# DLRM tower: 16-bit id halves, dense features loaded transposed, and tables loaded in two parts

**Profiler page.** The page is one execution under the profiler, slowest core; times in us unless marked ns, Lnnn a source line. Parts: engine busy times, 40 slices in busy tenths (PEclk is TensorE's granted clock), DMA queues, the critical chain, the costliest instruction groups (busy, mean ns, idle before and its releaser), DMA issues.

```text
span 401.5 us, 8866 instructions
## 1 busy us (share of the span) xinstructions
PE 357.1 (89%) x3104; PEld 352.2 (88%) x3104; DVE 232.8 (58%) x798; ACT 145.6 (36%) x300; POOL 274.0 (68%) x279
## 2 busy tenths in 40 slices
PE   0068368799999999999999999999999999999997
PEld 0067357799999999999999999999999999999986
DVE  0458445579850985369543985098527963493143
ACT  1043112641435225521544144522552154315522
POOL 2778777587777777777777777777777777773000
PEclk9998656999999999999999999999999999999999
DMA  4557864475236634464435523653455463831230
GB/s 115 196 166 125 222 181 122 78 133 151 67 90 110 155 79 98 69 161 117 86 70 150 137 58 86 124 150 70 98 85 147 110 93 67 162 89 33 37 73 1
DMA packets 54058, 43.77 MB, mean 109 GB/s; under 512 B 33374, under 2 KB 47958, under 8 KB 54042
## 3 DMA queue, kind: packets, MB, share of 16 engines
q1 hardware_dynamic: 44948, 24.18, 29.9%
q0 software_dynamic: 8704, 17.84, 16.6%
q10 hardware_dynamic: 390, 1.54, 1.0%
HBM read 37.78 MB, written 5.76 MB: 108 GB/s over the span
## 4 chain that ended last, share of the span: by engine, by line
PE 76%; DMA 15%; DVE 4%; SPq 2%; issue 1%; ACT 1%; DVEq 0%
PE lookup L652 29%; PE gram L688 24%; PE lookup L670 7%; DMA raw<-tbl 7%; DMA hot_ids_i<-hot_ids 7%; PE mlp L712 4%; PE mlp L713 4%; PE mlp L714 4%; DVE hot L515 2%; PE mlp L783 1%; DMA pair_products<-stage 1%; DVE hot_ids_h L501 1%; DMA inter<-pair_products 1%; SPq L295 1%; SPq L303 1%
## 5 line engine op out<-in xcount | busy, mean ns | idle before, releaser
L381 POOL DMA_INDIRECT rows<-tbl,idx x272 | 273.2, 1004 | 91.6 <-issue 84.5
L652 PE MATMUL lookup<-hot,table_high 125*128 125x256 f32 x576 | 151.8, 301 | 35.9 <-DVE table_low L522 22.3
L652 PEld LDWEIGHTS lookup<-hot,table_high 125*128 125x128 f32 x576 | 116.4, 202 | 38.5 <-issue 33.4
L652 PE MATMUL lookup<-hot,table_low 125*128 125x256 f32 x576 | 147.6, 294 | 0.0
L515 DVE TENSOR_SCALAR hot<-hot_ids_h 128x256 fp32r<-128x256 f16 x576 | 131.6, 301 | 1.6
L652 PEld LDWEIGHTS lookup<-hot,table_low 125*128 125x128 f32 x576 | 117.0, 203 | 0.0
L688 PE MATMUL gram<-emb 128*108 128x104 f32 x1024 | 100.0, 258 | 1.6 <-DVE emb L270 1.0
L688 PEld LDWEIGHTS gram<-emb 128*108 128x108 f32 x1024 | 98.8, 175 | 2.3 <-DVE emb L270 1.5
L427 ACT COPY stage<-gram 108x416 f32<-108x416 f32 x128 | 64.7, 505 | 36.1 <-PE gram L688 35.8
L270 DVE COPY emb<-lookup 128x512 f32<-128x512 f32 (+1 forms) x48 | 28.2, 598 | 74.7 <-PE lookup L670 55.5
L267 ACT COPY emb<-lookup 128x256 f32<-128x256 f32 x72 | 26.8, 373 | 115.3 <-PE lookup L652 111.7
(11 more groups left out here) (72 smaller groups left out, 277.3 us busy)
## 6 DMA issues: line engine op xcount, KB each, us to landing
pair_products<-stage SPq DMA_DIRECT2D x28, 175.5 KB
rows<-tbl,idx POOLq DMA_INDIRECT x272, 2.6
hot_ids_i<-hot_ids SPq DMA_DIRECT2D x8, 512.0 KB
hot_ids_i<-hot_ids SPq DMA_DIRECT2D x8, 384.0 KB
raw<-tbl SPq DMA_DIRECT2D x6, 500.0 KB
hot_ids_i<-hot_ids SPq DMA_DIRECT2D x8, 256.0 KB
inter<-pair_products SPq DMA_DIRECT2D x16, 117.0 KB
raw<-tbl ACTq DMA_DIRECT2D x3, 500.0 KB
```

What stands on the lines that cost most here:

```text
L381: nc.gpsimd.indirect_dma_start(rows[h][:, (1 + n) * EMBED:(2 + n) * EMBED], None, tables[f], bass.IndirectOffsetOnAxis(idx[:, tile, f:f + ...
L652: last = nc.tensor.matmul(lookup[fill % LOOKUP_BANKS][:, 0:SLAB], part[t][:, k * EMBED:(k + 1) * EMBED], hot[t % HOT_BUFFERS][0:ROW_PARTS, ...
```

**Starting point.**

| | before |
|---|---|
| median of 3 | 402.83 us (400.4 to 406.47) |
| the profiled execution's own time | 403.32 us |
| span of that execution | 401.5 us |
| TensorE busy (PE) | 357.1 us, 89% |
| VectorE busy (DVE) | 232.8 us, 58% |
| ScalarE busy (ACT) | 145.6 us, 36% |
| GpSimd busy (POOL) | 274.0 us, 68% |
| mean DMA rate | 109 GB/s, 43.77 MB |
| share of the chain that ended last | PE 76%, DMA 15%, DVE 4% |

**Computes.**

```python
e = jnp.stack([tbl_f[ids[:, f]] for f in range(26)], axis=1)         # 2048 x 26 x 128
combined = jnp.concatenate([dense[:, None, :], e], axis=1)
inter = jnp.einsum('bfd,bgd->bfg', combined, combined)
iu, ju = jnp.triu_indices(27, k=1)
z = jnp.concatenate([dense, inter[:, iu, ju]], axis=1)
h = jnp.concatenate([z, dense], axis=1)                               # 2048 x 607
h = jnp.maximum(h @ W_top1 + b_top1, 0.0)                             # 607 x 512
h = jnp.maximum(h @ W_top2 + b_top2, 0.0)                             # 512 x 256
y = h @ W_top3                                                        # 256 x 1
```

**Patch.**

- The nine rows of ids come from the host as the low 16 bits of each id, one array per slab; they load straight into `hot_ids`, one slot for each of the nine tables, with a semaphore per part. The conversion to 16-bit floats, its buffer and the wait of the queue for it are gone. The comparison reads int16 ids and takes the row number of a chunk from a column of float32 (`row_of_chunk`), where it took a constant.
- The dense features come transposed from the host, one load of 128x256 per slab; ScalarE copies them into `emb`, and the high and low parts are made from the loaded tile. TensorE transposes 17 blocks per tile where it transposed 18; gathered features move up by one place in their banks.
- Each of the nine tables is loaded by two DMAs, of 112 and of 13 partitions. ScalarE's queue issues tables 1, 3, 5 and 7, the sync queue 0, 2, 4, 6 and 8.
- The ids of the gathers load as the first tile's and then all the others; at the start all id parts are issued ahead of table 4.
- The order of lookups and transposes (`FILLS`) is the same.

```diff
@@ -30,10 +30,11 @@
 ROW_CHUNKS = ROWS // ROW_PARTS
+EVEN_PARTS = 112
 ONE_HOT_TABLES = [f for f, v in enumerate(VOCAB) if v == ROWS][:ONE_HOT]
...
 GATHERED = len(GATHER_TABLES)
-SLOTS = 1 + GATHERED
+SLOTS = GATHERED
@@ -227,9 +228,8 @@
         columns_loaded = sem("columns_loaded")
-        hot_ids_loaded = sem("hot_ids_loaded")
-        hot_ids_converted = sem("hot_ids_converted")
-        first_row_made = sem("first_row_made")
+        hot_ids_loaded = [sem(f"hot_ids_loaded{i}") for i in range(len(ID_PARTS))]
+        rows_of_chunks_made = sem("rows_of_chunks_made")
         ident_zeroed = sem("ident_zeroed")
@@ -264,35 +264,37 @@
             if h == "hot":
-                return copy(emb[:, :, :, SLOTS + b, :].rearrange("p h q j -> p (h q) j"),
+                return copy(emb[:, :, :, 1 + SLOTS + b, :].rearrange("p h q j -> p (h q) j"),
                             bank[:, 0:SLAB].rearrange("p (q j) -> p q j", j=GROUP))
             n = min(PER_BANK, SLOTS - b * PER_BANK)
-            return copy(emb[:, h, :, b * PER_BANK:b * PER_BANK + n, :].rearrange("p q f j -> p f q j"),
+            return copy(emb[:, h, :, 1 + b * PER_BANK:1 + b * PER_BANK + n, :].rearrange("p q f j -> p f q j"),
                         bank[:, 0:n * TILE].rearrange("p (f q j) -> p f q j", f=n, j=GROUP))
...
         def load_table(queue, t):
-            queue.dma_start(raw[t], tables[ONE_HOT_TABLES[t]].rearrange("(p k) d -> p (k d)", k=ROW_CHUNKS)
-                            ).then_inc(raw_loaded[t], 16)
+
+            src = tables[ONE_HOT_TABLES[t]].rearrange("(p k) d -> p (k d)", k=ROW_CHUNKS)
+            for part in (slice(0, EVEN_PARTS), slice(EVEN_PARTS, ROW_PARTS)):
+                queue.dma_start(raw[t][part, :], src[part, :]).then_inc(raw_loaded[t], 16)
...
         def _(sp):
-            def load_dense(slab, h):
-                src = dense[bass.ds(total(slab, SLAB, h * TILE), TILE), :]
+            def load_dense(slab):
                 if not is_first(slab):
-                    sp.wait_ge(lookup_filled, total(later(slab, -1), LOOKUP_FILLS, tile_fill(h, 0) + 1))
-                sp.dma_start(rows[h][:, 0:EMBED], src).then_inc(dense_loaded[h], 16)
+                    sp.wait_ge(dense_copied, total(slab, 1))
+                    sp.wait_ge(dense_placed, total(slab, 1))
+                sp.dma_start(dense_t[:, :], dense_by_slab[slab[1]]).then_inc(dense_loaded, 16)
...
                 lo, hi = ID_PARTS[part]
-                src = hot_ids[lo:hi, bass.ds(total(slab, SLAB), SLAB)].partition_broadcast(128)
-                if not (is_first(slab) and part == 0):
-
-                    sp.wait_ge(hot_ids_converted, total(slab, len(ID_PARTS), part))
-                sp.dma_start(hot_ids_i[:, 0:hi - lo, :], src).then_inc(hot_ids_loaded, 16)
+                if not is_first(slab):
+
+                    sp.wait_ge(hot_made, total(later(slab, -1), 2 * ONE_HOT, 2 * hi))
+                sp.dma_start(hot_ids[:, lo:hi, :], ids16[slab[1], lo:hi, :].partition_broadcast(128)
+                             ).then_inc(hot_ids_loaded[part], 16)
@@ -329,27 +331,22 @@
                 if not is_last(slab):
-                    load_dense(later(slab, 1), 0)
-                    load_hot_ids(later(slab, 1), 0)
-                    load_hot_ids(later(slab, 1), 1)
-                    load_dense(later(slab, 1), 1)
-                    load_hot_ids(later(slab, 1), 2)
+                    for part in range(len(ID_PARTS)):
+                        load_hot_ids(later(slab, 1), part)
+                    load_dense(later(slab, 1))
                 bounce(slab)
-            sp.dma_start(idx[:, 0:SLAB_TILES, :], ids[0:SLAB, :].rearrange("(n p) f -> p n f", p=TILE)
-                         ).then_inc(idx_loaded, 16)
+            sp.dma_start(idx[:, 0, :], ids[0:TILE, :]).then_inc(idx_loaded, 16)
             load_hot_ids(FIRST, 0)
             load_table(sp, 0)
-            load_dense(FIRST, 0)
+            load_hot_ids(FIRST, 1)
             load_table(sp, 2)
-            load_hot_ids(FIRST, 1)
-            load_dense(FIRST, 1)
+            load_hot_ids(FIRST, 2)
+            sp.dma_start(idx[:, 1:, :], ids[TILE:, :].rearrange("(n p) f -> p n f", p=TILE)).then_inc(later_idx_loaded, 16)
             load_table(sp, 4)
-            sp.dma_start(idx[:, SLAB_TILES:, :], ids[SLAB:, :].rearrange("(n p) f -> p n f", p=TILE)
-                         ).then_inc(later_idx_loaded, 16)
-            load_hot_ids(FIRST, 2)
-            for t in range(6, ONE_HOT):
-                load_table(sp, t)
+            load_dense(FIRST)
+            load_table(sp, 6)
+            load_table(sp, 8)
             sp.dma_start(w1p.rearrange("p (c n) -> p c n", c=PAIR_CHUNKS),
@@ -370,7 +367,7 @@
                     pool.wait_ge(idx_loaded, 16)
-                elif slab == 1 and h == 0:
+                elif tile == 1:
                     pool.wait_ge(later_idx_loaded, 16)
@@ -379,12 +376,12 @@
                     nc.gpsimd.indirect_dma_start(
-                        rows[h][:, (1 + n) * EMBED:(2 + n) * EMBED], None, tables[f],
+                        rows[h][:, n * EMBED:(n + 1) * EMBED], None, tables[f],
                         bass.IndirectOffsetOnAxis(idx[:, tile, f:f + 1], axis=0)).then_inc(
-                        gathered[h][(1 + n) // PER_BANK], 16)
-
-            nc.gpsimd.iota(first_row[:, :], pattern=[[1, 1]], base=0, channel_multiplier=ROW_CHUNKS,
-                           allow_small_or_imprecise_dtypes=True).then_inc(first_row_made, 1)
+                        gathered[h][n // PER_BANK], 16)
+
+            nc.gpsimd.iota(row_of_chunk[:, :], pattern=[[1, ROW_CHUNKS]], base=0, channel_multiplier=ROW_CHUNKS,
+                           allow_small_or_imprecise_dtypes=True).then_inc(rows_of_chunks_made, 1)
             nc.gpsimd.memset(ident[:, :], 0.0).then_inc(ident_zeroed, 1)
@@ -419,6 +416,14 @@
+            def place_dense(slab):
+
+
+                act.wait_ge(dense_loaded, total(slab, 16, 16))
+                act.wait_ge(lookup_filled, total(slab, LOOKUP_FILLS, 1))
+                nc.scalar.copy(emb[:, :, :, 0, :].rearrange("p h q j -> p (h q) j"),
+                               dense_t[:, :].rearrange("p (q j) -> p q j", j=GROUP)).then_inc(dense_placed, 1)
+
             def gram_evacuate(slab, h):
@@ -427,7 +432,7 @@
             def split_high(t):
-                act.wait_ge(raw_loaded[t], 16)
+                act.wait_ge(raw_loaded[t], 32)
                 nc.scalar.copy(table_high[t][:, :], raw[t]).then_inc(high_split, 1)
@@ -440,6 +445,8 @@
                     kind, t = FILLS[fill]
+                    if fill == tile_fill(0, 0):
+                        place_dense(slab)
                     if is_first(slab) and kind == "hot" and t + SPLIT_AHEAD < ONE_HOT:
@@ -466,7 +473,7 @@
-            for t in (1, 3, 5):
+            for t in range(1, ONE_HOT, 2):
                 load_table(act, t)
@@ -483,27 +490,16 @@
                         dve.wait_ge(lookup_filled, total(slab, LOOKUP_FILLS, fill + 1))
-                        if fill in (tile_fill(0, 0), tile_fill(1, 0)) and not is_first(slab):
-
-                            dve.wait_ge(dense_copied, total(slab, 1))
                         copy_lookup(nc.vector.tensor_copy, fill).then_inc(vector_emptied, 1)
...
-            def convert_hot_ids(slab, part):
-                dve.wait_ge(hot_ids_loaded, total(slab, len(ID_PARTS) * 16, 16 * (part + 1)))
-                if not is_first(slab):
-
-                    dve.wait_ge(hot_made, total(later(slab, -1), 2 * ONE_HOT, 2 * ID_PARTS[part][1]))
-
-                lo, hi = ID_PARTS[part]
-                nc.vector.tensor_scalar(hot_ids_h[:, lo:hi, :], hot_ids_i[:, 0:hi - lo, :], first_row[:, 0:1], None,
-                                        ALU.subtract).then_inc(hot_ids_converted, 1)
-                dve.wait_ge(hot_ids_converted, total(slab, len(ID_PARTS), part + 1))
-
             def make_hot(slab, t):
+                for part, (lo, _) in enumerate(ID_PARTS):
+                    if t == lo:
+                        dve.wait_ge(hot_ids_loaded[part], total(slab, 16, 16))
                 for k in range(ROW_CHUNKS):
@@ -512,8 +508,8 @@
                             dve.wait_ge(lookup_filled, total(later(slab, -back), LOOKUP_FILLS, hot_fill(prev) + 1))
-                    last = nc.vector.tensor_scalar(hot[t % HOT_BUFFERS][:, k, :], hot_ids_h[:, t, :],
-                                                   float(k), None, ALU.is_equal)
+                    last = nc.vector.tensor_scalar(hot[t % HOT_BUFFERS][:, k, :], hot_ids[:, t, :],
+                                                   row_of_chunk[:, k:k + 1], None, ALU.is_equal)
                     if k % HALF == HALF - 1:
@@ -561,14 +557,11 @@
             def copy_dense(slab):
-
-
-                dve.wait_ge(vector_emptied, total(slab, emptied(LOOKUP_FILLS - 1, True), emptied(tile_fill(1, 0), True)))
-
+                dve.wait_ge(dense_loaded, total(slab, 16, 16))
```

(39 more changed lines are left out.)

**Estimate beforehand.** The prediction took loads, then gathers, to bind the first slab and TensorE from 70 us on. Its sum was 402.8 - 21 (first slab) - 2 (transposes) + 3 = 383 us; it predicted 382, 8 times in 10 between 373 and 393.

**Effect.** The kernel after takes 414.5 us (median of 4, 413.4 to 415.4) against 403.1 us before (400.4 to 406.5): ratio 1.031, 95% interval 1.025 to 1.036. It is slower.

A forecast was written before the change was run, and what follows sets the result against it.

The forecast's parts named there:

- 21 us saved in the first slab: First slab: tables issued early, so the pair products start near 46 us, 21 us earlier than at 67.3 us.
- 2 us of transposes: All slabs: sixteen of 288 transposes fall away, two a slab at 0.135 us each, saving 2 us.
- From 70 us on little changes: After the first slab: TensorE binds, busy 42.6 of 45 us at full clock, so little changes there.
- The rival: Lookups: column comparison on int16 costs 0.4 us, 3 to 5 us a slab, end near 405 us; within 2% 0.06, slower 0.03.
- 2.5 us of TensorE for a table: Rival's yardstick: a table's eight comparisons at 0.4 us take 3.2 us against TensorE's 2.5 us.
- The loads: First slab: bound by its loads before; after the change the last table lands at 30 to 40 us.
- every table was issued in the first few microseconds: Start: without the conversion's wait in the queue, every table is issued in the first few microseconds.
- 28 to 30: First slab: gathers, nine per 10 us, begun by about 8 us; the first tile's 17th lands near 28 to 30 us.
- VectorE's chain: First slab: 72 comparisons at 0.23 us and nine splits, about as long as TensorE's 15 us.
- TensorE's 15 us: First slab, behind the 17th gather: six lookups of 16 matmuls at 0.156 us, 15 us.
- The clock dipped: First slab: if TensorE still starves a little and its clock dips, 2 to 4 us of the saving are lost.
- the 46 us of the forecast: First slab: the first pair products start near 46 us, where they started at 67.3 us before.

**Why the prediction was wrong.**

The forecast was 382 us: 21 us saved in the first slab, 2 us of transposes, little change after. It came out at 414.5 us. The main cause is the operand of the comparison. VectorE compares the ids with a per-partition column of float32 row numbers where it used a constant, and a comparison of 128x256 goes from 0.23 to 0.31 us. With the column alone put into the kernel before, it took 429.2 us instead of 404.5; with the constant put back into the kernel after, it took 395.6 instead of 414.5. That is 19 of the 32 us by which the forecast missed; the rest is not the column's, since even with the constant the kernel lay 3 us above the range of the forecast, 373 to 393 us.

- **"From 70 us on little changes" is the step that failed.** It was read from TensorE's share (42.6 of 45 us), and the dearer comparison went into the sum at nothing, although VectorE, busy 27 us of 43.5 in a slab, has slack only on average. The comparisons are not spread over the slab. Before, eight of them took 1.8 us against 1.9 to 2.0 us for the sixteen matmuls that use them; at 2.5 us VectorE sets the pace of the lookups. The lookup matmuls spread from 18.5 to 20.9 us in a slab, and the slab from 43.5 to 46.1 us. Over the whole kernel that was +17.2 us from the first pair products to those of the last slab.
- **The rival was named and priced, with far too small a chance.** The prediction had a comparison at 0.4 us with a column, 3 to 5 us a slab and an end near 405 us; it gave 6% to a time within 2% and 3% to a slower one. The size was 0.31 us and 2.6 us a slab; the end lay higher because the first slab gave 7.5 us and not 21. It set the comparisons against 2.5 us of TensorE for a table, which it had taken from a stretch of the first slab (6.88 us for 44 matmuls); at full pace the sixteen matmuls take 1.9 to 2.0 us. Against 2.5 us, a comparison of 0.31 us would have cost nothing; against 1.9 to 2.0 us anything above about 0.25 us costs. Nothing in the trace before had a comparison against a column (only the conversion read one, on other shapes), so its duration was unknown, and 576 of them stood beside the path with one or two tenths of a microsecond of room per table.
- **int16 is not the cause.** With the ids kept as int16 and a constant, the kernel before took 404.7 us against 404.5.
- **How the cost comes about.** The starts in the traces, comparison to comparison: with a constant 0.20 us, but about 0.33 for the one that runs when a gather on GpSimd ends; with a column 0.26 and about 0.47. Gathers start every 1.25 us, and with a column every fourth comparison meets one: (3 x 0.26 + 0.47) / 4 = 0.31 us. Both terms grew, the bare one by 0.06 us and the collision by some 0.07 to 0.08. With 6 of 17 gathers left out of the second tile of each slab but the first, the kernel after took 408.1 us, and in the two slabs in which one gather hung for 10.5 us while 40 comparisons ran, these took 0.265 us each and the slab 43.6 us. The Trainium skill, SBUF — State Buffer, section "SBUF: two separate sides", says that VectorE and GpSimd share a pair of ports as an exclusive lock: an instruction of VectorE in a two-port mode, or with two inputs in SBUF (this only against a GpSimd instruction that reads SBUF), and one of GpSimd can't hold it together, and the one that comes second "fully blocks". The trace agrees for those two gathers (10.5 us instead of 0.94); the others that ran beside comparisons in that kernel took 0.94 us in the median, and it was the comparisons that grew. In which mode the comparison runs, that it is this lock, and why a column should make it dearer, no run here shows.
- **The first slab gave 7.5 us instead of 21.** The loads did nearly what was forecast: the DMAs ran at 253 instead of 167 GB/s from 20 to 30 us, and were quiet by 50 us. Against the forecast, not every table was issued in the first few microseconds: one issue in the sync engine's queue took 13.7 us, and tables 6 and 8 went out at 20.7 to 22.0 us, but TensorE waited for neither. Two terms were missing. The gather that TensorE's transposes wait for landed at 33.3 us, 7.9 us after its issue under those full DMAs, and not at 28 to 30; and behind it VectorE, which can be only two one-hots ahead, needed 3.74 us a table (2.55 and 1.19) where the sum had TensorE's 2.5. The prediction called VectorE's chain about as long as TensorE's 15 us; 72 comparisons at 0.23 us and nine splits at 1.22 us are 27.5 us. The clock dipped, as the forecast allowed: after TensorE had stood 6.6 us for that gather, the granted clock of 30 to 40 us was 0.59, and the sixteen matmuls of the next table started 0.21 us apart (the level of 1.2 GHz) and took 3.43 us, where at the full clock, 2.4 GHz, they start 0.12 us apart and take 1.9. With the constant back, the pair products started at 55.5 us; with the transposes also moved behind later lookups, at 46.9 us, near the 46 us of the forecast.
- **Even then the saving doesn't reach the end.** That kernel took 393.3 us and not 382. GpSimd issues 272 gathers, most of them 1.25 to 1.3 us apart, from 7.8 us on before the change and from 5.4 us in the kernel after with the constant; the last began at 365.5 and at 360.4 us. 34 gathers at 1.29 us are 43.9 us, as much as a slab. The page shows GpSimd busy 68%, because the 0.30 us between two gathers counts as idle. That this is a limit is read from chains: in the kernel with the constant slabs are 44.0 us apart and TensorE waits for the gathers' landing, and with the transposes moved as well about 80% of the chain that ended last is gathers and the time between them. Leaving gathers out did not prove it: the kernel with 42 gathers fewer took 392.0 us, with slabs still 44.0 us apart; in the moved order TensorE waits some 1.2 us a slab for one-hots, as it already did with all the gathers. So how much of the 11 us between 393.3 and 382 us is the gathers' stays open.
- **The transposes** fell from 288 to 272, as forecast. At 0.135 us each that is 0.27 us a slab, an estimate that was lost in the larger terms and that no run took alone.

**What to carry to other kernels.**

Before an operand's kind is changed in an instruction that runs hundreds of times, price that form from a trace, or run it alone: compare the producer's time for one buffer with its consumer's, not the two engines' shares. An engine with 60% busy may have no room in the stretch where it feeds another one. And a saving in the head of a kernel counts only up to the next chain that runs from start to end: here the gathers, whose pace is the distance between their starts and not their busy time.

**What the runs showed of the hardware.**

A comparison of 128x256 into float32 (start to start, no gather ending) took 0.20 us against a constant and 0.26 us against a per-partition column, with int16 or float16 input alike. A gather that ended beside it added 0.13 us to the first and 0.20 us to the second. The other way round, an indirect DMA's instruction on GpSimd took 10.5 us instead of 0.94 while 40 comparisons ran without a gap; this happened twice in one trace of 230 gathers, and the longest in any trace with all 272 was 3.94 us. A gather's rows landed 7.9 us after its issue while the direct loads filled the DMAs; the page's median over all 272 gathers is 3.3 us.
